# Three edits in a fused attention and expert kernel: low parts ahead of sums, the last gate inside the activations, six casts on another engine

## The chip, the cores and the metric

The kernel runs on the 8 cores of one Trainium2 chip. Every core runs the same program on its own 14 of the 112 query positions of all 16 batches; the contexts and all weights are read in full by every core, and nothing is exchanged between cores. The metric is the device time in microseconds of the slowest core. The profiled execution shown is that of the slowest core (core 1).

## The reference

```
x  = x + attention(layernorm(x), ctx)        # x (16, 112, 256), ctx (16, 375, 256), 16 heads of 16
x  = x + ffn(layernorm(x))                   # 8 experts, hidden width 1024

attention: softmax(q k^T / 4) v w_out + b_out, k and v projected from ctx
ffn:  gate = relu(x gW1^T + gb1) gW2^T + gb2 ;  g = mean of gate over the batches      # one g (8) per query position
      W1 = sum_e g[e] eW1[e] ;  b1 = g eb1 ;  W2 = sum_e g[e] eW2[e] ;  b2 = g eb2
      y = relu(x W1^T + b1) W2^T + b2
```

All in float32. The gates g differ by query position, so a mixed weight is never built: the kernel runs every expert and scales either its input (first layer) or its output (second layer) by g[e].

## The kernel before

**Precision.** A float32 operand that TensorE is to read in its fast 32-bit form is split into a high part (a rounded copy) and a low part (the operand less its high part). A product is then three passes: high by high, high by low, low by high. So most operands cost one cast (the high part) and one subtraction (the low part) on ScalarE, VectorE (DVE in the rows) or GpSimd (POOL).

**Attention.** Keys are folded into the queries (`qt_parts`), so the scores of batch b are `qt` times the transposed context `ct` (L1065, 12 matmuls), their softmax weights (`probs`) are transposed on TensorE (L1106, 6), and the weights are multiplied with the context rows `cn` (L292 and L295, 18 in two kinds of passes). TensorE works in stages: stage s has the scores of batch s, the transposes of batch s-1 and the weighing of batch s-2. In stages 2 to 5 (`LATE_BATCHES`) it makes 8 further products (L1160), in front of the weighing, from which ScalarE and VectorE form the last rows of `qt_parts` (`unit_high` L596, `unit_low` L799). Every engine's order is written out by hand; engines meet at semaphores only.

What stands in stage s on the other engines:
- VectorE: the two row maxima of batch s (L781); in stages 2 to 5 two `unit_low`; the cast of the context of batch s+2, `context_high` (L777), which waits for its DMA and for the scores of batch s; in stages 2 to 5 the two `sums_out` of batch s-2 (L794, adds the two parts of a weighing) and then `probs_low` of batch s-1 (L786), in the other stages `probs_low` first.
- ScalarE: the cast of the context rows of batch s-1 (L552), the exponential of the first half of batch s (L564), in stages 2 to 5 two `unit_high` and the second exponential, `probs_high` of batch s-1 (L571), in the other stages the second exponential last.
- GpSimd: `context_low` of batch s+2 (L496), then `context_rows_low` of batch s (L501).
- SyncE issues the loads. That of the transposed context b waits for `context_low` of batch b-2, whose buffer it overwrites (L413).

What TensorE waits for in a stage: the scores for `context_low` (L1086) and, in stages 3 to 6, for a `unit_low` (L1090); the further products (L1221) and the transposes of batch b (L1099) for `probs_low` of the batch before; the transposes in stages 2 to 5 also for the first `unit_low` of the stage (L1103); the weighing for `sums_out` of the batch before (L1115).

**Experts.** 30 weight chunks (2 are done otherwise) pass through a ring of four buffers: load, high part on ScalarE (`chunk_high`, L583), low part on GpSimd or VectorE (L540, L983), products on TensorE (L307). The first layer accumulates all experts into `banks[A_BANKS]` over scaled inputs. Its sums get relu and are split into `ht_parts`. The second layer takes the experts in four pairs of four chunks. The product of an expert is scaled by its gate and added to `y_t` (`add_expert`, two VectorE instructions, L1032 and L1038); the last expert is done in two halves, and the last half ends the kernel together with its store.

Of the kernel before, what the change touches and what calls it, by code (L numbers as in the profile page):

```python
# [71 lines left out]
LOW_BY_POOL = (2, 3, 4)  # L72
PW = 2 * D
# [18 lines left out]
def build(nc, x, ctx_t, ctx_n, wq, wkt, wv, wo, bo, gw1, gb1, small, gb2, eb, w1, w2, out):  # L92
    with ExitStack() as stack:
# [106 lines left out]

        recip_rep = Region(at_gated, late.at).take("recip_rep", [P, 2, TOK], F32)
# [54 lines left out]
        qt_mm, qt_high, qt_low = sem("qt_mm"), sem("qt_high"), sem("qt_low")  # L256
        ct_first_act, ct_first_dve, ct_high, ct_low, cn_high, cn_low = sem("ct_first_act"), sem("ct_first_dve"), sem("ct_high"), sem("ct_low"), sem("cn_high"), sem("cn_low")
# [17 lines left out]
        h_mm, h_done, ht_high, ht_low = sem("h_mm"), sem("h_done"), sem("ht_high"), sem("ht_low")  # L275
        y_mm, y_mult, y_done, out_stored = sem("y_mm"), sem("y_mult"), sem("y_done"), sem("out_stored")
# [188 lines left out]
        def _(pool):  # L465
# [24 lines left out]
            def context_low(b):  # L490
                if b == 0:
                    pool.wait_ge(ct_first_act, 1)
                    pool.wait_ge(ct_first_dve, 1)
                else:
                    pool.wait_ge(ct_high, b)
                pool.tensor_tensor(ct_of(b)[:, 1], ct_raw_of(b), ct_of(b)[:, 0], ALU.subtract)\  # L496
                    .then_inc(ct_low, 1)
# [47 lines left out]
        def _(act):  # L545
# [81 lines left out]
            for s in range(2, B + 1):  # L627
                if 1 <= s - 1 < B - 1:
                    context_rows_high(s - 1)
                if s < B:  # L630
                    exp(s, 0)
                if s in LATE_BATCHES:
                    unit_high(late_unit(s, 0))
                    unit_high(late_unit(s, 1))
                    exp(s, 1)
                if 0 <= s - 1 < B:
                    probs_high(s - 1)
                if s < B and s not in LATE_BATCHES:
                    exp(s, 1)
                if s == B - 1:  # L640
                    context_rows_high(s)
                if s == B:
                    chunk_high(FIRST)
                    act.wait_ge(rw_done, 1)
                    act.activation(recip_parts[:, 0], recip_wide[:], ACT.Copy).then_inc(rw_high, 1)
                if s == 9:
                    act.wait_ge(wo_step, 1)
                    act.activation(wo_sb[:, :, C], wo_sum[:], ACT.Copy, scale=1.0 / C).then_inc(wo_step, 1)
                    act.activation(wo_neg[:], wo_sum[:], ACT.Copy, scale=-1.0 / C).then_inc(wo_step, 1)
                if s == 12:  # L650
                    act.wait_ge(x_aggr, TT)
                    act.activation(x_neg[:], x_mean[:, :, 0], ACT.Copy, scale=-1.0).then_inc(x_negated, 1)
                if s in (10, 11):
                    k = s - 10
                    act.wait_ge(wo_step, 3)
                    act.activation(wo_sb[:, k, 0:C], wo_sb[:, k, 0:C], ACT.Identity, bias=wo_neg[:, k:k + 1]).then_inc(wo_cent, 1)
                if s in (12, 13):
                    t = s - 12
                    act.wait_ge(x_negated, 1)
                    act.activation(x_sb[:, t], x_sb[:, t], ACT.Identity, bias=x_neg[:, t:t + 1]).then_inc(xb_cent, 1)  # L660
# [28 lines left out]

            for k in range(IT):  # L690
                tokens_gated_high(1, k)
# [5 lines left out]
            for n in range(FIRST + WPARTS, NCHUNK):  # L697
                if 4 <= n - 2 < E:
                    tokens_gated_high(n - 2)
                chunk_high(n)  # L700

# [7 lines left out]
        def _(dve):  # L709
# [92 lines left out]
            dve.tensor_reduce(pair_rows[:], block_rows[:].rearrange("p (r m) -> p m r", m=2), AX_X, ALU.add).then_inc(pairs_set, 1)  # L802
            dve.wait_ge(x_loaded[0], 16)
# [38 lines left out]
            for s in range(2, B + 1):  # L842
# [7 lines left out]
                if s + 2 < B:  # L850
                    context_high(s + 2)
                if s == 2:

                    dve.tensor_reduce(at_position[:], ident[0:ROWS, 0:ROWS].rearrange("p (j t) -> p t j", j=HH), AX_X, ALU.add)\
                        .then_inc(position_set, 1)

# [14 lines left out]
                if s in LATE_BATCHES:  # L871
                    for k in range(IT):
                        sums_out(s - 2, k)
# [10 lines left out]
                for k in range(IT):  # L884
                    if s not in LATE_BATCHES:
                        sums_out(s - 2, k)
# [91 lines left out]

            def chunk_lows(start, end):
# [47 lines left out]
            def add_expert(e, tiles=slice(0, IT), wait=None):  # L1027
# [3 lines left out]
                scaled = banks[:, y_bank(e, tiles.start), tiles.start * TOK:tiles.stop * TOK].rearrange("p (k t) -> p k t", k=count)  # L1031
                dve.tensor_tensor(scaled.rearrange("p k (b t) -> p (k b) t", b=B), scaled.rearrange("p k (b t) -> p (k b) t", b=B),  # L1032
# [7 lines left out]
            for pair in range(PAIRS):  # L1040
# [5 lines left out]
                if pair < PAIRS - 1:  # L1046
                    add_expert(2 * pair + 1)
            for k in range(IT):
# [4 lines left out]
        def _(pe):  # L1053
# [277 lines left out]
            def second_layer(pair, i, c):  # L1331
# [4 lines left out]
                if i == 0:  # L1336
                    pe.wait_ge(*chunk_low(n))
                    pe.wait_ge(ht_low, c + 1)
                if c == 0 and k == 0:
# [6 lines left out]
                for m in range(2):  # L1346
                    last = tile_three(pe, banks[:, y_bank(e, k), k * TOK:k * TOK + TOK], lambda a: w_parts[:, slot(n), a, m, at:at + P],
                                      lambda b: ht_parts[:, 2 * c + m, b], first=c == 0 and m == 0 and (k == 0 or e == E - 1),
# [81 lines left out]
```

## Time and profile before

| | before |
|---|---|
| median of 3 runs | 197.01 us (196.88 to 197.42) |
| profiled execution, device time | 198.2 us |
| its span, slowest core (core 1) | 196.5 us |
| spans of cores 0 to 7 | 195.1, 196.5, 194.9, 194.3, 194.1, 194.6, 194.5, 195.6 us |
| granted TensorE clock | 1.000 on core 1, 0.997 or more on all |
| TensorE busy | 188.3 us (96%) |
| VectorE, ScalarE, GpSimd busy | 124.8, 97.7, 118.4 us (64%, 50%, 60%) |
| DMA queue q1 | 54.9% of 16 engines' span |

The busy shares are of the whole span. The attention stages last to about 95 us, a serial middle part to about 110 us, and the experts' layers from there to 193.5 us. A span is counted from the first to the last instruction of a core; the device time of this execution is 1.7 us above its slowest core's span. A row of a timeline gives the start, the duration, engine, line, operation, destination and sources, count, and in brackets how long the engine stood idle before it and what ended that.

### The profile page before, as it was taken

What the parts mean: (1) busy time and instruction counts of PE and PEld (TensorE: products, weight loads), DVE (VectorE), ACT (ScalarE), POOL (GpSimd) and SP (SyncE); (2) the same over time, 40 slices, a digit from 0 to 9 for tenths busy, and PEclk for the clock granted to TensorE, in tenths of its full rate; (3) what the DMA queues carried; (4) which work ended last, traced back from release to release, by engine and by line L of the source; (5) the groups of instructions that cost most, each with busy time, mean ns of one, the idle gap of its engine ahead of it and who ended that gap; (6) DMA issues with size and microseconds to landing.
All of it is one profiled execution on the core that took longest, in us unless ns stands there. A gap on an engine that the chain in (4) does not pass through costs nothing.

```text
span 196.5 us, 3830 instructions; the slowest of 8 cores (194.1 to 196.5 us)
## 1 busy us (share of the span) xinstructions
PE 188.3 (96%) x1502; PEld 177.4 (90%) x1502; DVE 124.8 (64%) x232; ACT 97.7 (50%) x181; POOL 118.4 (60%) x76
## 2 busy tenths in 40 slices
PE   6989989999999979999999999999999999999993
PEld 6977778889998879999769999999999999999993
DVE  1776898884996897777645699719013463453623
ACT  2157857764635746768661255744445533344200
POOL 4068396785996997865863189976584443333400
PEclk9999999999999999999999999999999999999999
DMA  5925567868589889940262300773977675662001
GB/s 114 276 84 158 158 152 185 223 137 256 140 207 285 248 191 291 284 176 2 63 173 90 107 0 11 213 210 98 327 214 218 191 216 170 188 208 103 3 0 47
DMA packets 13362, 31.52 MB, mean 160 GB/s; under 512 B 1632, under 2 KB 6688, under 8 KB 13344
## 3 DMA queue, kind: packets, MB, share of 16 engines
q1 hardware_dynamic: 13072, 31.15, 54.9%
q8 instruction: 12, 0.20, 0.4%
q10 hardware_dynamic: 272, 0.13, 0.3%
q14 instruction: 6, 0.05, 0.1%
HBM read 31.04 MB, written 0.23 MB: 159 GB/s over the span
## 4 chain that ended last, share of the span: by engine, by line
PE 70%; DVE 9%; DMA 8%; POOL 6%; ACT 3%; issue 2%; POOLq 0%
PE banks L307 41%; DMA ct_raw<-in_ctx_t 8%; PE banks L1065 7%; PE banks L1131 4%; POOL ct_parts L496 3%; PE banks L292 3%; PE banks L1280 3%; PE banks L1106 2%; DVE ct_parts L777 2%; DVE qt_parts L799 2%; POOL cn_parts L501 2%; DVE ut L794 2%; PE banks L295 2%; PE banks L1160 1%; PE banks L1235 1%
## 5 line engine op out<-in xcount | busy, mean ns | idle before, releaser
L540 POOL TENSOR_TENSOR w_parts<-raw,w_parts 128x1024 fp32r<-128x1024 f32 x20 | 48.7, 2446 | 31.8 <-ACT w_parts L583 27.1
L583 ACT ACTIVATE w_parts<-raw 128x1024 fp32r<-128x1024 f32 x30 | 31.8, 1059 | 31.7 <-PE banks L307 29.0
L307 PE MATMUL banks<-ht_parts,w_parts 128*128 128x224 f32 x384 | 43.0, 274 | 0.0
L307 PEld LDWEIGHTS banks<-ht_parts,w_parts 128*128 128x128 f32 x384 | 43.0, 192 | 0.0
L496 POOL TENSOR_TENSOR ct_parts<-ct_raw,ct_parts 128x752 fp32r<-128x752 f32 x15 | 27.2, 1816 | 21.6 <-DVE ct_parts L777 13.7
L307 PE MATMUL banks<-gated_parts,w_parts 128*128 128x224 f32 x336 | 38.2, 275 | 0.0
L307 PEld LDWEIGHTS banks<-gated_parts,w_parts 128*128 128x128 f32 x336 | 37.8, 192 | 0.1
L1065 PE MATMUL banks<-ct_parts,qt_parts 128*112 128x376 f32 x180 | 34.1, 336 | 0.6 <-DVE qt_parts L799 0.6
L1065 PEld LDWEIGHTS banks<-ct_parts,qt_parts 128*112 128x112 f32 x180 | 30.3, 175 | 1.4 <-DVE qt_parts L799 0.8
L292 PE MATMUL banks<-pt_parts,cn_parts 128*128 128x448 f32 (+1 forms) x90 | 30.8, 389 | 0.0
L501 POOL TENSOR_TENSOR cn_parts<-cn_raw,cn_parts 128x768 fp32r<-128x768 f32 x15 | 28.0, 1865 | 4.2 <-ACT cn_parts L552 4.2
L983 DVE TENSOR_TENSOR w_parts<-raw,w_parts 128x1024 fp32r<-128x1024 f32 x10 | 12.3, 1229 | 21.3 <-ACT w_parts L583 21.3
L564 ACT ACTIVATE probs<-banks,minus_max 112x375 f32<-112x375 f32 x32 | 18.4, 576 | 13.4 <-DVE minus_max L781 13.3
L295 PE MATMUL banks<-pt_parts,cn_parts 128*128 128x224 f32 (+1 forms) x90 | 19.3, 269 | 0.0
L295 PEld LDWEIGHTS banks<-pt_parts,cn_parts 128*128 128x128 f32 (+1 forms) x90 | 17.1, 190 | 0.8
L292 PEld LDWEIGHTS banks<-pt_parts,cn_parts 128*128 128x128 f32 (+1 forms) x90 | 15.9, 190 | 1.8 <-issue 1.3
L794 DVE TENSOR_REDUCE ut<-banks 128x224 f32<-128x448 f32 x30 | 17.2, 615 | 0.0
L552 ACT ACTIVATE cn_parts<-cn_raw 128x768 fp32r<-128x768 f32 x15 | 12.7, 847 | 8.6 <-DMA cn_raw<-in_ctx_n 8.4
L777 DVE CAST ct_parts<-ct_raw 128x752 fp32r<-128x752 f32 x14 | 12.0, 854 | 7.3 <-DMA ct_raw<-in_ctx_t 7.3
L781 DVE TENSOR_REDUCE minus_max<-banks 112x1 f32<-112x375 f32 x32 | 16.2, 540 | 0.4 <-PE banks L1065 0.4
L786 DVE TENSOR_TENSOR pt_parts<-banks,pt_parts 128x672 fp32r<-128x672 f32 x16 | 13.6, 852 | 2.2 <-ACT pt_parts L571 2.1
L571 ACT ACTIVATE pt_parts<-banks 128x672 fp32r<-128x672 f32 x16 | 11.7, 729 | 4.5 <-PE banks L1106 4.5
(123 smaller groups left out, 204.2 us busy)
## 6 DMA issues: line engine op xcount, KB each, us to landing
raw<-in_w SPq DMA_DIRECT2D x30, 512.0 KB, 4.5
cn_raw<-in_ctx_n SPq DMA_DIRECT2D x15, 384.0 KB, 5.4
ct_raw<-in_ctx_t SPq DMA_DIRECT2D x15, 375.0 KB, 6.1
z_raw<-in_w SPq DMA_DIRECT2D x2, 512.0 KB, 8.2
cn_last_raw<-in_ctx_n SPq DMA_DIRECT2D x1, 384.0 KB, 5.5
ct_third_raw<-in_ctx_t SPq DMA_DIRECT2D x1, 375.0 KB, 7.9
wq_raw<-in_wq SPq DMA_DIRECT2D x1, 256.0 KB, 4.4
wk_raw<-in_wkt SPq DMA_DIRECT2D x1, 256.0 KB, 4.7
```

The source lines that it names most:

```text
L292: return pe.matmul(banks[:, bank, 0:2 * width], left(0), right.rearrange("p a t -> p (a t)"), start=first, stop=last)
L295: return pe.matmul(banks[:, bank, 0:width], left(1), right[:, 0], start=False, stop=False)
L307: mm = pe.matmul(out_ap, left(a), right(b), start=first and n == 0, stop=last and n == len(PASSES) - 1, skip_group_check=True)
L496: pool.tensor_tensor(ct_of(b)[:, 1], ct_raw_of(b), ct_of(b)[:, 0], ALU.subtract)\
L501: pool.tensor_tensor(cn_of(b)[:, 1], cn_raw_of(b), cn_of(b)[:, 0], ALU.subtract)\
L540: pool.tensor_tensor(w_parts[:, slot(n), 1], raw[:, slot(n)], w_parts[:, slot(n), 0], ALU.subtract)\
L564: act.activation(probs[:, b % 2, half, 0:NKV], banks[0:ROWS, score_bank(b, half), 0:NKV], ACT.Exp, bias=minus_max[:, b, half:half + 1], ac ...
L583: act.activation(w_parts[:, slot(n), 0], raw[:, slot(n)], ACT.Copy).then_inc(w_high, 1)
L777: dve.tensor_copy(ct_of(b)[:, 0], ct_raw_of(b)).then_inc(ct_high, 1)
L781: dve.tensor_reduce(minus_max[:, b, half:half + 1], banks[0:ROWS, score_bank(b, half), 0:NKV], AX_X, ALU.max, negate=True).then_inc(max_do ...
L794: dve.tensor_reduce(ut[:, k, b, :], banks[:, u_bank(b, k), 0:4 * ROWS].rearrange("p (a r) -> p r a", a=2), AX_X, ALU.add)\
L1065: mm = pe.matmul(banks[0:ROWS, score_bank(b, half), 0:KVE], qt_parts[:, i, k, b, half * ROWS:half * ROWS + ROWS], ct_of(b)[:, j, k, :], st ...
```

## The change

- In stages 2 to 5 VectorE does `probs_low` of batch s-1 ahead of the two `sums_out`, as in the other stages. The reduction that makes `at_position` moves from stage 2 to the start of the program, after `pair_rows`.
- In stages 6 to 11 the cast of the transposed context of batch s+2 (8 to 13) is an activation on ScalarE after the second exponential. It waits for the same DMA and the same scores. GpSimd waits for a semaphore of its own (`ct_high_act`) for these.
- The gate of the last expert goes inside its activations: in the second layer's first pair VectorE multiplies relu of the hidden sums by that gate in place (`last_hidden_scaled`, four instructions), ScalarE makes the high parts `ht_last` (`last_hidden_high`, four, between chunks of the second pair's end), and VectorE the low parts (`last_hidden_low`, four, at the end of the second pair). TensorE reads `ht_last` for the last expert, and waits for `last_low`. The multiplication (L1032) in front of the last expert's two additions goes.

```diff
+CAST_BY_ACT = (8, 9, 10, 11, 12, 13)
+        ht_last = Region(at_gated, late.at).take("ht_last", [P, HT, 2, TOK], F32R)
...
# GpSimd, context_low(b)
+                elif b in CAST_BY_ACT:
+                    pool.wait_ge(ct_high_act, CAST_BY_ACT.index(b) + 1)
                 else:
-                    pool.wait_ge(ct_high, b)
+                    pool.wait_ge(ct_high, b - sum(1 for i in CAST_BY_ACT if i < b))
...
# ScalarE, stage s
                 if s < B and s not in LATE_BATCHES:
                     exp(s, 1)
+                if s + 2 in CAST_BY_ACT:
+                    act.wait_ge(*ct_arrived(s + 2))
+                    act.wait_ge(sc_mm[1], s + 1)
+                    act.activation(ct_of(s + 2)[:, 0], ct_raw_of(s + 2), ACT.Copy).then_inc(ct_high_act, 1)
...
+            def last_hidden_high(i):
+                act.wait_ge(last_scaled, i + 1)
+                act.activation(ht_last[:, 2 * i:2 * i + 2, 0, :],
+                               banks[:, A_BANKS[i], 0:2 * TOK].rearrange("p (j t) -> p j t", j=2), ACT.Copy).then_inc(last_high, 1)
...
                 chunk_high(n)
+                if S * E + 8 <= n < S * E + 8 + PC:
+                    last_hidden_high(n - S * E - 8)
...
# VectorE, stage s
-                if s + 2 < B:
+                if s + 2 < B and s + 2 not in CAST_BY_ACT:
                     context_high(s + 2)
-                if s == 2:
-
-                    dve.tensor_reduce(at_position[:], ...
...
-                if s in LATE_BATCHES:
-                    for k in range(IT):
-                        sums_out(s - 2, k)
                 if 0 <= s - 1 < B:
                     probs_low(s - 1)
...
                 for k in range(IT):
-                    if s not in LATE_BATCHES:
-                        sums_out(s - 2, k)
+                    sums_out(s - 2, k)
...
+            def last_hidden_scaled(i):
+
+                pre = banks[:, A_BANKS[i], 0:2 * TOK].rearrange("p (q t) -> p q t", t=NT)
+                dve.wait_ge(h_mm, ST)
+                dve.wait_ge(ht_low, i + 1)
+                dve.scalar_tensor_tensor(out=pre, in0=pre, scalar=0.0,
+                                         in1=gate_rep[:, E - 1].unsqueeze(1).to_broadcast([P, 2 * B, NT]), op0=ALU.max, op1=ALU.mult)\
+                    .then_inc(last_scaled, 1)
+
+            def last_hidden_low(i):
+                dve.wait_ge(last_high, i + 1)
+                dve.tensor_tensor(ht_last[:, 2 * i:2 * i + 2, 1, :], banks[:, A_BANKS[i], 0:2 * TOK].rearrange("p (j t) -> p j t", j=2),
+                                  ht_last[:, 2 * i:2 * i + 2, 0, :], ALU.subtract).then_inc(last_low, 1)
...
# VectorE, add_expert
+                if e == E - 1:
+                    need(dve, y_done, e)
+                    dve.tensor_tensor(y_t[:, tiles], scaled, y_t[:, tiles], ALU.add).then_inc(y_done, 1)
+                    return
...
+                if pair == 0:
+                    for i in range(PC):
+                        last_hidden_scaled(i)
+                if pair == 1:
+                    for i in range(PC):
+                        last_hidden_low(i)
...
# TensorE, second_layer
+                if e == E - 1:
+                    pe.wait_ge(last_low, c + 1 if k == 1 else PC)
...
-                                      lambda b: ht_parts[:, 2 * c + m, b], ...
+                                      lambda b: (ht_last if e == E - 1 else ht_parts)[:, 2 * c + m, b], ...
```

VectorE in stages 2 and 3, before (`minus_max` is a row maximum, `qt_parts` a `unit_low`, `ct_parts` the cast, `ut` the two sums, `pt_parts` a `probs_low`):

```order
L781 TENSOR_REDUCE minus_max<-banks 112x1 x2
L799 TENSOR_TENSOR qt_parts<-banks,qt_parts 128x2x9x28 x2
L777 CAST ct_parts<-ct_raw 128x752
L854 TENSOR_REDUCE at_position<-ident 112x14
L794 TENSOR_REDUCE ut<-banks 128x224 x2
L786 TENSOR_TENSOR pt_parts<-banks,pt_parts 128x2x3x112
L781 TENSOR_REDUCE minus_max<-banks 112x1 x2
L799 TENSOR_TENSOR qt_parts<-banks,qt_parts 128x2x9x28 x2
L777 CAST ct_parts<-ct_raw 128x752
L794 TENSOR_REDUCE ut<-banks 128x224 x2
L786 TENSOR_TENSOR pt_parts<-banks,pt_parts 128x2x3x112
```

and in the changed kernel (its own line numbers):

```order
L798 TENSOR_REDUCE minus_max<-banks 112x1 x2
L816 TENSOR_TENSOR qt_parts<-banks,qt_parts 128x2x9x28 x2
L794 CAST ct_parts<-ct_raw 128x752
L803 TENSOR_TENSOR pt_parts<-banks,pt_parts 128x2x3x112
L811 TENSOR_REDUCE ut<-banks 128x224 x2
L798 TENSOR_REDUCE minus_max<-banks 112x1 x2
L816 TENSOR_TENSOR qt_parts<-banks,qt_parts 128x2x9x28 x2
L794 CAST ct_parts<-ct_raw 128x752
L803 TENSOR_TENSOR pt_parts<-banks,pt_parts 128x2x3x112
L811 TENSOR_REDUCE ut<-banks 128x224 x2
```

The low part now stands directly behind the cast, the sums directly in front of the next stage's row maxima, and `at_position` is gone from the stage.

ScalarE from the second exponential of stage 6 to that of stage 7, before (`cn_parts` is the cast of context rows, `pt_parts` a `probs_high`):

```order
L564 ACTIVATE probs,sums<-banks,minus_max 112x375
L552 ACTIVATE cn_parts<-cn_raw 128x768
L564 ACTIVATE probs,sums<-banks,minus_max 112x375
L571 ACTIVATE pt_parts<-banks 128x2x3x112
L564 ACTIVATE probs,sums<-banks,minus_max 112x375
```

and in the changed kernel, with the cast behind each second exponential:

```order
L570 ACTIVATE probs,sums<-banks,minus_max 112x375
L649 ACTIVATE ct_parts<-ct_raw 128x752
L558 ACTIVATE cn_parts<-cn_raw 128x768
L570 ACTIVATE probs,sums<-banks,minus_max 112x375
L577 ACTIVATE pt_parts<-banks 128x2x3x112
L570 ACTIVATE probs,sums<-banks,minus_max 112x375
L649 ACTIVATE ct_parts<-ct_raw 128x752
```

The cast of batch 8 now stands between the exponentials of batches 6 and 7, in front of the context rows of batch 6.

## Rows read from the trace of the kernel before

**Rows 1.** Span and granted clock of core 5.
```profile
core 5: 194.6 us, clock 1.000
```

**Rows 2.** Timeline of TensorE, core 1, stages 2 to 4, 6, 11 and 12.
```profile
25.71 0.74 PE L1106 MATMUL banks<-ident,probs 112*128 112x112 f32 x6
26.22 2.28 PE L1065 MATMUL banks<-ct_parts,qt_parts 128*112 128x376 f32 x12
29.14 0.71 PE L1160 MATMUL banks<-q_pairs,wk_raw 32*128 32x252 f32 x8 [0.64 <-DVE pt_parts L786]
...
31.78 0.74 PE L1106 MATMUL banks<-ident,probs 112*128 112x112 f32 x6
32.29 2.29 PE L1065 MATMUL banks<-ct_parts,qt_parts 128*112 128x376 f32 x12
34.51 0.71 PE L1160 MATMUL banks<-q_pairs,wk_raw 32*128 32x252 f32 x8
...
43.03 2.27 PE L1065 MATMUL banks<-ct_parts,qt_parts 128*112 128x376 f32 x12
45.14 0.74 PE L1106 MATMUL banks<-ident,probs 112*128 112x112 f32 x6
...
69.90 0.77 PE L1106 MATMUL banks<-ident,probs 112*128 112x112 f32 x6 [1.03 <-DVE pt_parts L786]
...
74.46 0.74 PE L1106 MATMUL banks<-ident,probs 112*128 112x112 f32 x6
```

**Rows 3.** Chain that ended last, core 1: start, duration, instruction.
```profile
26.03 0.87 DVE ct_parts L777
...
27.17 1.06 DVE ut L794 x2
28.23 0.76 DVE pt_parts L786
28.99 0.47 DVE minus_max L781
...
34.71 0.67 ACT probs L564 x2
35.38 0.49 ACT qt_parts L596
...
35.89 0.52 DVE qt_parts L799
...
36.49 0.67 DVE qt_parts L799
37.16 0.47 DVE ct_parts L777
```

**Rows 4.** Timeline of ScalarE, core 1, stage 2.
```profile
26.49 0.73 ACT L571 ACTIVATE pt_parts<-banks 128x672 fp32r<-128x672 f32 x1 [0.73 <-PE banks L1106]
```

**Rows 5.** Timeline of VectorE, core 1, stage 10 and end.
```profile
66.53 1.80 DVE L777 CAST ct_parts<-ct_raw 128x752 fp32r<-128x752 f32 x1 [0.58 <-DMA ct_raw<-in_ctx_t]
...
193.54 0.40 DVE L1032 TENSOR_TENSOR banks<-banks,gate_rep 128x224 f32<-128x224 f32 x1 [1.19 <-PE banks L307]
```

**Rows 6.** Timeline of GpSimd, core 1, stage 10.
```profile
66.08 1.85 POOL L501 TENSOR_TENSOR cn_parts<-cn_raw,cn_parts 128x768 fp32r<-128x768 f32 x1
```

**Rows 7.** Costliest groups of the page, a cast on ScalarE.
```profile
L552 ACT ACTIVATE cn_parts<-cn_raw 128x768 fp32r<-128x768 f32 x15 | 12.7, 847 | 8.6 <-DMA cn_raw<-in_ctx_n 8.4
```

**Rows 8.** Timeline of VectorE, core 5, stage 13.
```profile
79.06 0.55 DVE L777 CAST ct_parts<-ct_raw 128x752 fp32r<-128x752 f32 x1 [1.16 <-DMA ct_raw<-in_ctx_t]
```

**Rows 9.** Timeline of TensorE, core 5, stage 14.
```profile
81.73 0.74 PE L1106 MATMUL banks<-ident,probs 112*128 112x112 f32 x6
```

**Rows 10.** Timeline of VectorE, core 7, stage 12.
```profile
76.44 0.55 DVE L777 CAST ct_parts<-ct_raw 128x752 fp32r<-128x752 f32 x1 [2.63 <-DMA ct_raw<-in_ctx_t]
```

**Rows 11.** Timeline of TensorE, core 7, stage 13.
```profile
77.90 0.77 PE L1106 MATMUL banks<-ident,probs 112*128 112x112 f32 x6 [0.42 <-DVE pt_parts L786]
```

**Rows 12.** Windows, core 1: stretch, length, busy PE, PEld, DVE, ACT, POOL, clock.
```profile
161.00:172.00 11.00, 11.00 (x101) 11.00 (x100) 5.15 (x7) 4.25 (x4) 5.09 (x3) 1.00 0.62 193
```

More of the change, by code:

```diff
@@ L256, in build @@
         qt_mm, qt_high, qt_low = sem("qt_mm"), sem("qt_high"), sem("qt_low")
+        ct_high_act = sem("ct_high_act")
         ct_first_act, ct_first_dve, ct_high, ct_low, cn_high, cn_low = sem("ct_first_act"), sem("ct_first_dve"), sem("ct_high"), sem("ct_low"), sem("cn_high"), sem("cn_low")
@@ L275, in build @@
         h_mm, h_done, ht_high, ht_low = sem("h_mm"), sem("h_done"), sem("ht_high"), sem("ht_low")
+        last_scaled, last_high, last_low = sem("last_scaled"), sem("last_high"), sem("last_low")
         y_mm, y_mult, y_done, out_stored = sem("y_mm"), sem("y_mult"), sem("y_done"), sem("out_stored")
@@ L802, in _ @@
             dve.tensor_reduce(pair_rows[:], block_rows[:].rearrange("p (r m) -> p m r", m=2), AX_X, ALU.add).then_inc(pairs_set, 1)
+            dve.wait_ge(ident_set, 1)
+            dve.tensor_reduce(at_position[:], ident[0:ROWS, 0:ROWS].rearrange("p (j t) -> p t j", j=HH), AX_X, ALU.add)\
+                .then_inc(position_set, 1)
             dve.wait_ge(x_loaded[0], 16)
@@ L849, in _ @@
                     unit_low(late_unit(s, 1))
-                if s + 2 < B:
+                if s + 2 < B and s + 2 not in CAST_BY_ACT:
                     context_high(s + 2)
-                if s == 2:
-                    dve.tensor_reduce(at_position[:], ident[0:ROWS, 0:ROWS].rearrange("p (j t) -> p t j", j=HH), AX_X, ALU.add)\
-                        .then_inc(position_set, 1)
                 if s == 8:
@@ L1347, in second_layer @@
                     last = tile_three(pe, banks[:, y_bank(e, k), k * TOK:k * TOK + TOK], lambda a: w_parts[:, slot(n), a, m, at:at + P],
-                                      lambda b: ht_parts[:, 2 * c + m, b], first=c == 0 and m == 0 and (k == 0 or e == E - 1),
+                                      lambda b: (ht_last if e == E - 1 else ht_parts)[:, 2 * c + m, b], first=c == 0 and m == 0 and (k == 0 or e == E - 1),
                                       last=c == PC - 1 and m == 1)
```

## The prediction

> **What bounds the kernel now.** I read the spans of the cores first, then TensorE's waits and timeline, then the chain that ended last, then the helpers' timelines around the edits. TensorE is busy for 96% of the span at full clock, so only what makes it stand, or what follows its last product, can move the time. Outside the front of the program it stands in three places.
>
> First, in stage 3 the further products wait 0.64 us for `probs_low` of batch 1 [rows 2]. In stages 2 to 5 a chain through VectorE and ScalarE runs at nearly TensorE's pace: row maximum, exponential, `unit_high`, `unit_low`, cast, sums, `probs_low`, next row maximum [rows 3].
>
> Second, from stage 6 on a stage of TensorE takes 74.46 - 69.90 = 4.56 us when nothing is late. On core 1 the five stages from 45.14 to 69.90 took 24.76 us, 1.96 more than 5 x 4.56 [rows 2]. The last of these losses is a chain: VectorE stands at the cast of batch 12 until its load lands at 66.5, the cast takes 1.80 us, and the low part that the transposes need stands behind it [rows 5, 2]. Core 5 never stands there, and its span of 194.6 [rows 1] is 1.9 us under core 1's 196.5. So the slowest core is the one whose loads come late.
>
> Third, after the last product VectorE multiplies for 0.40 us before it may add [rows 5].
>
> **The tail.** The last multiplication goes: 0.40 us and 0.02 for the step to the addition. Nothing lies beside it, so every core gains 0.42. In its place come four in-place multiplications and four low parts on VectorE, 448 elements each, and four activations on ScalarE. The multiplication that stays for seven experts has the same size as the new ones: two sums of 448 elements took 1.06 in the chain [rows 3], so I take 0.6 each, some 2.4 us at the end of the first pair and 2.4 at the end of the second. VectorE stands idle for 5.85 of 11 us there, ScalarE for 6.75 [rows 12]. What is queued behind them on VectorE is a chunk's low part. TensorE passes 101 products in 11 us [rows 12], so a pair of 96 takes 10.5 and its fourth chunk is wanted 7.8 us after its start. The low part now ends 1.3 (two additions' worth of `add_expert`) + 2.4 + 1.2 = 4.9 us after that start, 2.9 early. The load behind it is issued 2.4 later, and has the rest of a pair to land. Cost: nothing. Twice my price for the new instructions, 4.8 us, would outlast the 2.9 left by 1.9 us once per pair; no row here speaks for that, and no gain can come of them, as TensorE's products are the same number.
>
> **The low part ahead of the sums.** It is ready 1.06 us earlier, and `at_position` (the 0.27 between the cast's end at 26.90 and the sums at 27.17 [rows 3]) leaves the stage for a place where VectorE waits for the first load. The wait of 0.64 in stage 3 goes. But `probs_low` has a wait of its own, for `probs_high`. In stage 2 that ends at 26.49 + 0.73 = 27.22 [rows 4], after the cast's end at 26.90, and the sums used to fill this gap. Followed through with the durations of the chain [rows 3]:
> - Stage 2: `probs_low` 27.24 to 28.00, sums to 29.06, first row maximum of stage 3 to 29.53 (before 29.46).
> - Stage 3: exponential 0.67, `unit_high` 0.49, `unit_low` 0.52 and three steps of 0.02: 31.25. The transposes need it, so they start at 31.3, not 31.78 [rows 2]: 0.48 earlier. The second `unit_low` (0.08 + 0.67) ends at 32.0, and the next scores start at 32.05 (before 32.29): of the gain 0.24 is left.
> - The cast ends at 32.47. `probs_high` starts 0.78 after the transposes (26.49 - 25.71 [rows 2, 4]) and ends at 32.8. `probs_low` to 33.6, sums 34.65, row maximum 35.1 (before 34.69, where the chain has the exponential at 34.71 [rows 3]), first `unit_low` 36.85, second 37.6, scores 37.65. TensorE by itself would be there at 32.05 + 2.22 + 2.64 + 0.51 = 37.42, the three steps by [rows 2]. So the gain is gone: before, these scores started at 32.29 + 5.35 = 37.64.
> - One more such stage: the loop is now transposes to `probs_high` 0.78 + 0.73, `probs_low` 0.76, sums 1.06, maximum 0.47, exponential 0.67, `unit_high` 0.49, `unit_low` 0.52, steps 0.15: 5.63 us, against TensorE's own 5.35. The scores of stage 6 start at 43.25, before 43.03 [rows 2]: a loss of 0.22.
>
> So this edit gives 0.64 and takes 0.86. From both sides: if the low part's early end were all that counts it would be -0.64; if the gap opened fully in each of stages 3 to 5 it would be 3 x 0.28 - 0.24 = +0.6. I take +0.22, on all cores.
>
> **The casts on ScalarE.** Off VectorE go six casts, of 0.47 us when alone [rows 3] and up to 1.80 when GpSimd is at work: that one started at 66.53, GpSimd's subtraction ran from 66.08 to 67.93, and the cast ended 0.4 after it [rows 5, 6]. The Trainium skill ("SBUF — State Buffer", section "Who interferes with whom") says that whichever of a two-port VectorE operation and a GpSimd operation starts first holds the shared port pair, and the other blocks fully; the trace agrees. By that rule ScalarE's cast would never be stretched, which changes no term below, as it is the cast's place that counts.
>
> On ScalarE a cast takes 0.85 [rows 7]. The Trainium skill ("Perfetto Trace Analysis", section "Optimizing Scalar/DVE Operations") says that an operation with a VectorE performance mode is faster there than on ScalarE; the trace agrees, 0.47 against 0.85. By it the sum of this edit would be a loss of 0.38 per cast, if casts were on the path.
>
> What moves is who stands still when a load is late. VectorE no longer does in stages 6 to 11: `probs_low` follows the row maxima. ScalarE does, and behind it are the cast of context rows and the next exponential, which TensorE wants nearly a whole stage later. Per stage ScalarE has 2 x 0.67 + 0.73 + 0.85 + 0.85 = 3.8 of 4.56 us. So the 1.96 us of core 1 go, all that stage 6 to 11 lost.
>
> Against that, the cast now starts behind an exponential, a `probs_high` and another exponential (2.07) instead of behind the second row maximum (0.47): up to 1.6 us later when the load is there [rows 3, 4]. GpSimd's low part and the load two batches on follow it. Batches 14 and 15 are still cast by VectorE. On core 5 the cast of batch 15 stood for its load until 79.06 [rows 8]; 1.6 later it is 80.66, plus 0.47 and 0.76 for `probs_low` is 81.9, where the transposes start at 81.73 + 0.22 = 81.95 [rows 9]: just in time. On core 7 the load of batch 14 came so late that TensorE already stands 0.42 [rows 10, 11]. GpSimd's own queue, which was late there anyway, passes on half of the 1.6, so that core loses about 0.8 more there while it gets back what it lost earlier.
>
> How much that is in a timed run: the median is 197.01, the span of the slowest core then about 197.01 - 1.7 (the profiled run's 198.2 - 196.5) = 195.3. Core 5, which never stands, has 194.6 [rows 1]. So late loads cost some 0.7 us in a timed run, less than in the profiled one. Of these I expect 0.2 to come back in stages 12 and 13: -0.5. Bounds: -0.7, and on the other side + 1.6.
>
> **The sum.** -0.42 + 0.22 - 0.5 = -0.70. On the profiled execution's own time, with its late core 1: the slowest would then be core 7, 198.2 - 0.9 - 0.2 = 197.1. Against the median: 197.01 - 0.7 = **196.3 us**.
>
> **Rivals.**
> - *The stall only moves.* The loads of batches 14 and 15 come 0.8 to 1.6 us later, and VectorE still stands at them, so the slowest core keeps its 0.7. For it: core 7 stands there already [rows 11], core 5 is 0.05 from it. Against: stages 8 to 11 lost more than 12 and 13 on core 1. Time: 197.01 - 0.42 + 0.22 = 196.8.
> - *The stall grows (slower).* At the cast of batch 14 the full 1.6 us reaches TensorE on the core whose loads are slowest: 0.42 + 1.6 = 2.0 us stand in stage 13, in place of 0.7 in all. Time: 197.01 - 0.2 + 1.3 = 198.1. It decides as soon as a timed run's load takes as long as core 7's in the profile. Against: ScalarE's cast is 1.6 late only when nothing else was.
> - *The reorder keeps its gain.* If `probs_high` comes earlier than reckoned, because the transposes do, the 0.64 stays. Time: 197.01 - 0.42 - 0.64 - 0.5 = 195.4. Against: rows 4, where it is later than the cast's end.
>
> **How the numbers follow.** Forecast 0.45, the stall moves 0.28, grows 0.14, reorder keeps its gain 0.13. The forecast's own range is 195.9 to 196.7. A measurement of this kernel can't tell less than 0.3%, 0.6 us, from no change: 196.4 to 197.6. Faster by over that: three quarters of the forecast and nearly all of the last, 0.46. Within: the rest of the forecast and the moved stall, 0.39. Slower: 0.15. Range 195.4 to 197.4.
>
> **What the profile after would show.** Right: TensorE's transposes in stage 3 at about 31.3 and its scores of stage 6 some 0.2 us later relative to the start of stage 3 than before; VectorE idle in front of `probs_low` in stages 3 to 5 by about a third of a microsecond; no wait of the transposes for `probs_low` in stages 7 to 11; waits of VectorE for the context's load only in stages 12 and 13, longer than before; one addition of 0.39 behind the last product. Wrong: a wait of TensorE for `ct_parts` low parts or for an exponential in stages 7 to 12 would mean that ScalarE can't carry the casts; a wait in front of the last expert's products that the eight new instructions are not hidden; scores of stage 6 earlier than before that the loop was not closed.

## The result and the profile after

The changed kernel took **197.59 us** in the median of 20 runs, the kernel before 197.02 in as many. The ratio is 1.0043, with a 95% interval of 1.0029 to 1.0058: slower by 0.6 to 1.1 us. The forecast was 196.3, with a range of 195.4 to 197.4: the time lies outside, and the sign is the other one. On the chip of runs 9 and 10 below the clock of cores 4 to 7 was 0.83 to 0.96 in every execution, with the kernel before too, so those two runs are compared by the largest span of cores 0 to 3.

Spans of the profiled execution (198.25 us), by core:

```profile
core 0: 194.2 us, clock 1.000
core 1: 195.3 us, clock 1.000
core 2: 196.5 us, clock 1.000
core 3: 196.3 us, clock 1.000
core 4: 195.1 us, clock 1.000
core 5: 195.2 us, clock 0.998
core 6: 194.6 us, clock 1.000
core 7: 194.2 us, clock 1.000
```

The slowest core is no longer core 1 but core 2. First the early stages, since they are alike on all cores. TensorE's timeline on core 1, to be held against [rows 2]:

```profile
31.80 0.77 PE L1141 MATMUL banks<-ident,probs 112*128 112x112 f32 x6 [0.43 <-DVE qt_parts L816]
...
37.79 0.77 PE L1141 MATMUL banks<-ident,probs 112*128 112x112 f32 x6 [0.46 <-DVE qt_parts L816]
...
43.77 0.77 PE L1141 MATMUL banks<-ident,probs 112*128 112x112 f32 x6 [0.42 <-DVE qt_parts L816]
```

The wait of 0.64 us for `probs_low` ahead of stage 3's further products [rows 2] is gone. In its place the transposes of each of the stages 3, 4 and 5 wait for the `unit_low` of the same stage. The transposes of stages 2 to 6 start 5.96, 5.99, 5.98 and 2.67 us apart (25.84 to 46.44), 20.60 in all; before they were 6.07, 5.35, 5.39 and 2.62 apart, 19.43. That is **+1.17 us, on all eight cores** within 0.05. The two starts of before on core 1 that [rows 2] leave out:

```profile
37.13 0.74 PE L1106 MATMUL banks<-ident,probs 112*128 112x112 f32 x6
...
42.52 0.74 PE L1106 MATMUL banks<-ident,probs 112*128 112x112 f32 x6
```

What links one stage to the next is the chain of waits. One turn of it on core 1 (start, duration, instruction):

```profile
31.80 0.78 PE banks L1141 x6
32.58 0.02 issue
32.60 0.74 ACT pt_parts L577
33.35 0.02 issue
33.37 0.86 DVE pt_parts L803
34.23 1.06 DVE ut L811 x2
35.29 0.47 DVE minus_max L798
35.76 0.02 issue
35.78 0.03 ACT probs L570
35.81 0.43 issue
36.24 0.02 ACTq L90
36.26 0.19 ACT probs L570
36.45 0.49 ACT qt_parts L602
36.94 0.02 issue
36.96 0.69 DVE qt_parts L816
37.65 0.14 issue
37.79 0.78 PE banks L1141 x6
```

Transposes, high part, low part, both sums, row maximum, exponential, `unit_high`, `unit_low`, and the next transposes: a closed loop of 5.99 us. TensorE's own work of a stage is 5.35, so it stands for the difference. VectorE, which had work in this place before (the sums, [rows 3]), now stands ahead of the low part:

```profile
33.37 0.86 DVE L803 TENSOR_TENSOR pt_parts<-banks,pt_parts 128x672 fp32r<-128x672 f32 x1 [0.67 <-ACT pt_parts L577]
34.15 1.15 DVE L811 TENSOR_REDUCE ut<-banks 128x224 f32<-128x448 f32 x2
35.21 0.99 DVE L798 TENSOR_REDUCE minus_max<-banks 112x1 f32<-112x375 f32 x2
36.96 1.27 DVE L816 TENSOR_TENSOR qt_parts<-banks,qt_parts 128x504 fp32r<-128x504 f32 x2 [0.76 <-ACT qt_parts L602]
```

At the end of the program (VectorE, core 1) a single instruction follows the last product where two did [rows 5], and the new instructions of the last expert's hidden activations stand between additions:

```profile
161.86 2.22 DVE L995 SCALAR_TENSOR_TENSOR banks<-banks,gate_rep 128x448 f32<-128x448 f32 x4
...
172.58 2.21 DVE L1001 TENSOR_TENSOR ht_last<-banks,ht_last 128x448 fp32r<-128x448 f32 x4
...
192.81 0.39 DVE L1059 TENSOR_TENSOR y_t<-banks,y_t 128x224 f32<-128x224 f32 x1 [1.62 <-PE banks L311]
```

They cost TensorE nothing. The windows of core 1, in the columns of [rows 12], have VectorE busy for 2.28 us more and TensorE without a gap:

```profile
161.00:172.00 11.00, 11.00 (x101) 11.00 (x100) 7.43 (x11) 5.82 (x8) 5.62 (x3) 1.00 0.65 195
```

Between stages 6 and 11 the casts are on ScalarE, 0.83 to 0.84 us each, and no core's transposes wait in stages 7 to 11. On core 2 they wait later, in stage 14, behind VectorE's cast of batch 15 in stage 13 (first row VectorE, second TensorE), and core 3 waits 0.50 us at the same place:

```profile
82.14 0.55 DVE L794 CAST ct_parts<-ct_raw 128x752 fp32r<-128x752 f32 x1 [2.64 <-DMA ct_raw<-in_ctx_t]
```
```profile
83.61 0.77 PE L1141 MATMUL banks<-ident,probs 112*128 112x112 f32 x6 [0.63 <-DVE pt_parts L803]
```

The account closes on both cores to 0.1 us. Core 1: its transposes of stage 2 start 0.13 later, the early stages cost 1.17, the 1.96 of late loads [rows 2] are gone, the tail gives 0.42: -1.08, and the span went from 196.5 to 195.3. Core 2: 0.06 earlier, 1.17 more, 0.42 less, and two waits of 0.63 and 0.20 that it did not have: +1.52, and the span went from 194.9 to 196.5.

### The profile page after: what moved, and what is told of

Same layout as the page of the kernel before. It is cut to its first block, busy times and chain, and to the rows that moved or that the text cites. A ratio compares the mean times of both kernels' runs of the same rounds, so it can differ in the third digit from the quotient of the medians.

```text
span 196.5 us, 3845 instructions; the slowest of 8 cores (194.2 to 196.5 us)
## 1 busy us (share of the span) xinstructions
PE 188.7 (96%) x1502; PEld 177.6 (90%) x1502; DVE 122.8 (62%) x232; ACT 103.3 (53%) x191; POOL 118.6 (60%) x76
## 4 chain that ended last, share of the span: by engine, by line
PE 65%; DVE 9%; DMA 8%; POOL 8%; ACT 5%; issue 3%; ACTq 0%; POOLq 0%
PE banks L311 41%; DMA ct_raw<-in_ctx_t 8%; PE banks L1100 5%; POOL ct_parts L502 4%; PE banks L1166 4%; PE banks L1315 3%; PE banks L1141 3%; POOL cn_parts L507 3%; DVE ut L811 3%; DVE pt_parts L803 3%; ACT pt_parts L577 3%; PE banks L1195 2%; PE banks L296 1%; DVE qt_parts L816 1%; PE banks L1270 1%
## 5 line engine op out<-in xcount | busy, mean ns | idle before, releaser
L546 POOL TENSOR_TENSOR w_parts<-raw,w_parts 128x1024 fp32r<-128x1024 f32 x20 | 49.8, 2498 | 30.7 <-ACT w_parts L589 26.0
L311 PE MATMUL banks<-ht_parts,w_parts 128*128 128x224 f32 x336 | 37.8, 275 | 0.0
L311 PEld LDWEIGHTS banks<-ht_parts,w_parts 128*128 128x128 f32 x336 | 37.7, 192 | 0.0
L1141 PE MATMUL banks<-ident,probs 112*128 112x112 f32 x96 | 12.0, 261 | 2.1 <-DVE qt_parts L816 1.3
L1141 PEld LDWEIGHTS banks<-ident,probs 112*128 112x128 f32 x96 | 10.1, 140 | 3.9 <-issue 3.0
```

Of the source, the lines that this page charges most:

```text
L311: mm = pe.matmul(out_ap, left(a), right(b), start=first and n == 0, stop=last and n == len(PASSES) - 1, skip_group_check=True)
L546: pool.tensor_tensor(w_parts[:, slot(n), 1], raw[:, slot(n)], w_parts[:, slot(n), 0], ALU.subtract)\
L1141: last = pe.transpose(banks[:, 4 + half, c * ROWS:c * ROWS + ROWS], probs[:, b % 2, half, c * P:c * P + P], ident[0:ROWS, 0:ROWS])
```

## The experiments

Theory A: the order in stages 2 to 5 makes the closed loop, and its length over 5.35 is what is paid. Theory B: the casts on ScalarE, or the loads behind them, cost the time. The time of each run is the median of all its executions; ratios are to the kernel before on the same chip, with a 95% interval. The expectations reckon from 197.0 us for the kernel before; on the chips of runs 1 to 8 it took 196.70, so the ratios are what to compare.

**1. The order alone.** The kernel before, with this one edit:

```
-                if s in LATE_BATCHES:
-                    for k in range(IT):
-                        sums_out(s - 2, k)
...
                 for k in range(IT):
-                    if s not in LATE_BATCHES:
-                        sums_out(s - 2, k)
+                    sums_out(s - 2, k)
```

> The kernel before with only the low part ahead of the sums in stages 2 to 5 (at_position stays in stage 2, casts and gate as before). Theory A, the closed loop (transposes, probs_high, probs_low, sums, row maximum, exponential, unit_high, unit_low, transposes: 5.98 us a stage in the changed kernel's trace against TensorE's 5.35): each of stages 3 to 5 takes 5.98 us, TensorE waits 0.4 us for the first unit_low in each, no wait of 0.64 for probs_low; from the transposes of stage 2 to those of stage 6 20.6 us, before 19.4; time 197.0 + 1.2 = 198.2. Theory B, the casts (what was lost was lost to loads of batches 14 and 15 that come later): this kernel keeps the casts, so 197.0 or, with the 0.64, 196.4.

Measured: 197.59 us, ratio **1.0049** (1.0033 to 1.0066). The steps between the transposes add up to 20.59 us, and the three waits for `unit_low` are there. This edit alone makes the kernel as slow as the whole change does, within the intervals. Stage 2 takes 5.96 us here too, with `at_position` still in it.

**2. The gate alone.** The kernel before, with the last gate inside the last expert's hidden activations (all parts of the diff with `last_scaled`, `last_high`, `last_low`, and the single addition).

> The kernel before with only the last expert's gate inside its activations. Theory A and B both: 0.42 us gained at the end on every core and nothing else moved, 196.6. A third theory, C, that the eight VectorE and four ScalarE instructions push a chunk's low part into TensorE's way: a wait in front of L307's products in the second layer, and 197.0 or above.

Measured: 196.29 us, ratio **0.9981** (0.9970 to 0.9993), which is 0.37 us less. The early steps are those of before, and no product of the second layer waits on any core, so the third theory of this expectation (its own C, not the one of run 5) falls.

**3. The casts alone.** The kernel before, with `CAST_BY_ACT` and what reads it.

> The kernel before with only the casts of batches 8 to 13 on ScalarE. Theory A: VectorE no longer stands at loads in stages 6 to 11, TensorE doesn't stand in stages 7 to 11, but can stand by 0.2 to 0.6 us in stages 13 and 14 on the cores with the slowest loads; 196.7 to 197.1. Theory B: the later loads cost more than the stalls that went, 197.4 or above, with waits of 0.5 us and more for probs_low in stages 13 and 14 on several cores.

Measured: 196.61 us, ratio **0.9999** (0.9978 to 1.0020): no gain or loss above about 0.4 us. No transposes of stages 7 to 16 wait, on any core of the profiled execution, and yet the time is that of before. The spans are 193.5 to 194.8 us all the same: the transposes of stage 2 start between 24.75 (core 0) and 25.96 us (core 1), and from there to the end every core takes 168.8 to 169.0.

**4. The old order in the changed kernel.** The edit of run 1 backwards:

```
+                if s in LATE_BATCHES:
+                    for k in range(IT):
+                        sums_out(s - 2, k)
                 if 0 <= s - 1 < B:
                     probs_low(s - 1)
...
                 for k in range(IT):
-                    sums_out(s - 2, k)
+                    if s not in LATE_BATCHES:
+                        sums_out(s - 2, k)
```

> The changed kernel with the sums ahead of the low part again in stages 2 to 5 (at_position at the start, casts on ScalarE and gate as changed). Theory A: stages 4 and 5 take 5.35 again, the stage 3 wait for probs_low is 0.64 - 0.27 = 0.37; 197.0 - 0.42 - 0.27 - 0.2 = 196.1. Theory B: as slow as the changed kernel, 197.4 to 197.6.

Measured: **195.83 us**, ratio **0.9960** (0.9947 to 0.9973), with run 6 the lowest of all. TensorE on core 0:

```profile
36.29 0.74 PE L1145 MATMUL banks<-ident,probs 112*128 112x112 f32 x6
...
41.68 0.74 PE L1145 MATMUL banks<-ident,probs 112*128 112x112 f32 x6
```

The steps are 5.83, 5.34, 5.39 and 2.62: 19.18. So theory A stands, in both directions, and B falls: with casts and gate as in the changed kernel the time is below before.

**5. The row maximum ahead of the sums.** Is it the loop's length, or the place of the low part itself (theory C)? In the changed kernel:

```
-                if s < B:
+                if s < B and s - 1 not in LATE_BATCHES:
                     row_max(s, 0)
...
+                if s in LATE_BATCHES:
+                    row_max(s + 1, 0)
                 for k in range(IT):
                     sums_out(s - 2, k)
```

> The changed kernel, except that in stages 2 to 5 VectorE takes the next stage's first row maximum right behind the low part of the probabilities, and the two sums of the contexts after it. Theory A (in the changed kernel stages 2 to 5 run at a closed loop of 5.99 us: transposes, high part, low part, the two sums, row maximum, exponential, unit's high and low part, next transposes): the sums (1.06 us) leave the loop, 5.99 - 1.06 = 4.93 us is below TensorE's own 5.35, so the transposes of stages 3, 4 and 5 come 5.3 to 5.5 us apart, TensorE waits under 0.1 us ahead of the further products and the time is 0.991 to 0.995 of the kernel before (195.0 to 195.8 us), at or below the 195.83 of the old order. Theory C (it is the low part's place behind a later high part that costs, whatever stands behind it, since VectorE idles 0.67 us ahead of it in each stage): the idle time stays and is paid, the spacing stays near 6.0 and the time is 1.003 to 1.005 of the kernel before.

Measured: 196.14 us, ratio 0.9972 (0.9952 to 0.9992). VectorE stands even longer ahead of the low part, 1.03 us, and yet the steps are shorter by half a microsecond (core 0):

```profile
38.25 0.86 DVE L803 TENSOR_TENSOR pt_parts<-banks,pt_parts 128x672 fp32r<-128x672 f32 x1 [1.03 <-ACT pt_parts L577]
39.02 0.54 DVE L798 TENSOR_REDUCE minus_max<-banks 112x1 f32<-112x375 f32 x1
39.48 1.15 DVE L811 TENSOR_REDUCE ut<-banks 128x224 f32<-128x448 f32 x2
40.54 0.54 DVE L798 TENSOR_REDUCE minus_max<-banks 112x1 f32<-112x375 f32 x1
40.99 1.26 DVE L816 TENSOR_TENSOR qt_parts<-banks,qt_parts 128x504 fp32r<-128x504 f32 x2
```

Theory C falls. But the steps are 5.50, 5.50, 5.50 and 2.62, not 5.35: 19.12, against 19.18 with the old order, and I had expected less. The timelines of the same core in the next turn show a second loop, through the bank that the first sum reads (first three rows VectorE, then TensorE):

```profile
43.75 0.86 DVE L803 TENSOR_TENSOR pt_parts<-banks,pt_parts 128x672 fp32r<-128x672 f32 x1 [1.04 <-ACT pt_parts L577]
44.53 0.54 DVE L798 TENSOR_REDUCE minus_max<-banks 112x1 f32<-112x375 f32 x1
44.98 1.15 DVE L811 TENSOR_REDUCE ut<-banks 128x224 f32<-128x448 f32 x2
```
```profile
42.21 0.74 PE L1143 MATMUL banks<-ident,probs 112*128 112x112 f32 x6
...
44.83 0.74 PE L1143 MATMUL banks<-ident,probs 112*128 112x112 f32 x6
45.74 0.44 PE L296 MATMUL banks<-pt_parts,cn_parts 128*128 128x448 f32 x1 [0.18 <-DVE ut L811]
```

The weighing at 45.74 starts 0.14 us after the first sum ends (44.98 and half of the pair's 1.15 with the overlap of 0.08: 45.60). Transposes 0.78, high part 0.76 with its step, low part 0.86, maximum 0.46, first sum 0.54, step 0.14 and, in the turn before, the 1.97 from that product (40.24) to the next transposes (42.21) make 5.51. The product at 45.74 stands in stage 6, where it is late as well: directly behind the transposes, as in run 6, it would have started 0.4 us earlier. So the step from the transposes of stage 6 to those of stage 7 is 4.91 to 4.96 us on the eight cores of this run, and 4.54 to 4.56 in run 4. By the steps up to stage 7 this order takes 24.06 us on core 0, the old one of run 4 23.74, the kernel before 23.97. The time missed what was expected (0.991 to 0.995) by these two: the stages at 5.50 and the 0.4 in stage 6.

**6. One sum on each side of the low part.** In the changed kernel:

```
+                if s in LATE_BATCHES:
+                    sums_out(s - 2, 0)
                 if 0 <= s - 1 < B:
                     probs_low(s - 1)
...
                 for k in range(IT):
-                    sums_out(s - 2, k)
+                    if s not in LATE_BATCHES or k:
+                        sums_out(s - 2, k)
```

> The changed kernel, except that in stages 2 to 5 one of the two sums stands ahead of the low part and the other behind it. Theory A: the loop has one sum of 0.53 us in it, 5.99 - 0.53 = 5.46 us, just over TensorE's own 5.35: the transposes come 5.4 to 5.6 us apart, VectorE idles 0.1 to 0.2 us ahead of the low part, and the time is 0.995 to 0.998 of the kernel before (195.8 to 196.3 us). Theory C: with some idle time left ahead of the low part, about half of the loss stays, 1.000.

Measured: 195.95 us, ratio **0.9963** (0.9941 to 0.9984). The steps are 5.52, 5.46, 5.45 and 2.65, 19.07 to 19.11 in all on the eight cores. The loop, forecast at 5.46 by taking one sum out of it, has that length in the second and third step; the first is 0.06 longer, which is not explained. VectorE has a gap of 0.14 us between the first sum's end and the low part (core 1, 32.16 to 32.30), as expected. TensorE on core 0:

```profile
36.47 0.77 PE L1144 MATMUL banks<-ident,probs 112*128 112x112 f32 x6
...
41.92 0.77 PE L1144 MATMUL banks<-ident,probs 112*128 112x112 f32 x6
```

**7. As 5, with all casts on VectorE** (`CAST_BY_ACT = ()`).

> As the kernel with the row maximum ahead of the sums in stages 2 to 5, but with all casts of the contexts on VectorE as in the kernel before. If the move of the casts is worth nothing (its run alone gave 0.9999, 0.9978 to 1.0020), the time is that of the kernel with the casts on ScalarE within 0.2 us. If the casts pay once the early stages are quicker (earlier stages make the loads of batches 10 to 13 later against their use), it is 0.3 to 0.8 us slower than that kernel, with a wait ahead of the scores of one of stages 11 to 14 on the cores whose loads are late.

Measured: 196.12 us, ratio 0.9969 (0.9951 to 0.9986), against 196.14 with the casts on ScalarE, on the same chip. In the profiled execution no transposes of stages 7 to 14 wait. With run 3 that makes two pairs in which the move of the casts gives nothing that can be told from zero.

**8. The position mask alone.** The kernel before, with the reduction of `at_position` ahead of the statistics.

> The kernel before, with one edit: the position mask's reduction (0.34 us) stands ahead of the first statistics on VectorE rather than in stage 2. It follows the start of the ident, which is there early, and the first stage waits for nothing of it. In the kernel with the old order and all else of the change the step from stage 2 to stage 3 was 5.83 us against 6.07 before, 0.24 shorter. If that 0.24 is this move, the transposes of stages 2 and 3 come 5.83 us apart here and the time is 0.9985 to 0.9992 of the kernel before (196.4 to 196.55 us); if the later stages take it back by waiting for their loads, the time is 1.000.

Measured: 196.41 us, ratio 0.9992 (0.9971 to 1.0013), not to be told from no change. The step of stage 2 is 5.77 to 5.85 us on the eight cores, against 6.05 to 6.10, and the wait ahead of the further products fell from 0.64 to 0.38. So 0.24 us go from the profile here; the changed kernel, whose stage 2 is bound by the loop, can't use them (5.96 us with the move, and 5.96 without it in run 1).

**9 and 10. Stage 2 by itself.** Both are the changed kernel with the old order in stages 3 to 5; in stage 2 run 9 splits the sums as run 6 does, and run 10 keeps the low part ahead of both.

```
+                if s in LATE_BATCHES:
+                    for k in range(1 if s == 2 else IT):
+                        sums_out(s - 2, k)
...
-                    sums_out(s - 2, k)
+                    if s not in LATE_BATCHES or s == 2 and k:
+                        sums_out(s - 2, k)
```

> The changed kernel, except that stages 3 to 5 have their sums ahead of the low part again (the order of before) and stage 2 has one sum ahead of the low part and one behind it. If a stage is the longer of TensorE's own work (5.35 to 5.39 us in stages 3 to 5 with the old order) and the loop of its order (5.52 us for the split in stage 2, by the run with the split everywhere), the steps between the transposes of stages 2 to 6 are 5.52, 5.35, 5.39 and 2.62 = 18.9 us, 0.27 less than with the old order everywhere (19.17), and the time is 0.9940 to 0.9960 of the kernel before (195.5 to 195.9 us), the quickest so far. If the 0.27 is taken back by later loads of the contexts, the time is that of the old order, 0.996, and the steps are as said but a wait of 0.2 to 0.9 us stands in stages 11 to 14.

> The changed kernel, except that stages 3 to 5 have their sums ahead of the low part again; stage 2 alone keeps the low part ahead of both sums. Theory A (the loop's length is what is paid): stage 2's step is 5.96 us as in the changed kernel, against 5.81 for the old order there with the mask's reduction moved, then 5.35, 5.39 and 2.62: 19.3 us, 0.15 more than with the old order everywhere, the time 0.996 to 0.998 of the kernel before (195.9 to 196.3 us), and the wait of 0.39 us ahead of the further products is gone for one of 0.42 ahead of the transposes. Theory D (the edit was right for stage 2, where TensorE waited for the low part, and wrong only in stages 3 to 5, where it did not): the step is 5.81 less the 0.39 wait, 5.42 us, the sum 18.8 and the time 0.994.

The largest span of cores 0 to 3 is 194.8 us with the kernel before (median of 11), **193.8** in run 9 (11), 194.05 in run 10 (8). The steps are 5.52, 5.53, 5.39, 2.62 in run 9, 19.06, and 5.96, 5.51, 5.39, 2.61 in run 10, 19.48. Theory D falls: also in stage 2, where TensorE did wait for the low part, the edit replaces one wait by another of about the same size (core 0 of run 10):

```profile
30.61 0.77 PE L1145 MATMUL banks<-ident,probs 112*128 112x112 f32 x6 [0.42 <-DVE qt_parts L816]
31.15 2.28 PE L1104 MATMUL banks<-ct_parts,qt_parts 128*112 128x376 f32 x12
33.48 0.71 PE L1199 MATMUL banks<-q_pairs,wk_raw 32*128 32x252 f32 x8
```

Both missed a term: stage 3, in the old order, takes 5.50 to 5.55 on the cores of these two runs, not 5.35. The last row shows it, as TensorE's products at 33.48 start 0.14 us after the low part of that stage ends (VectorE: start 32.49, 0.85 long). Where the transposes start right behind `unit_low`, the rest of VectorE's queue (second `unit_low`, cast, both sums, low part) is longer than TensorE's way to those products. So the split in stage 2 alone gains nothing over the split everywhere, 19.06 against 19.08.

## Why the prediction was wrong

Two terms of the sum failed. Forecast were -0.70 us, and the medians show +0.57, so 1.27 are to be explained: 0.74 lie in the reorder (+0.96 by run 1, forecast +0.22), 0.48 in the casts (-0.02 by run 3, forecast -0.5) and 0.05 in the tail.

**The larger one, which alone turns the sign, is the sum of the loop** in the part on the low part ahead of the sums. The mechanism was named there: a loop from transposes to transposes over three engines, longer than TensorE's own 5.35, with an idle VectorE ahead of the low part. It was sized 5.63 us; it measured 5.99. The terms:

| term | forecast | chain after |
|---|---|---|
| transposes and high part, with steps | 1.51 | 1.56 |
| `probs_low` | 0.76 | 0.86 |
| sums, row maximum, exponential, `unit_high` | 2.69 | 2.69 |
| `unit_low` | 0.52 | 0.69 |
| the steps from there on and between engines | 0.15 | 0.18 |
| in all | 5.63 | 5.98 |

Two terms make 0.27 of the 0.35. Both were read from a chain in which the instruction did something else [rows 3]. The low part's 0.76 is what it adds behind the sums on the same engine, end to end; started after idle time it lasts 0.86. The 0.52 of the first `unit_low` is the piece up to where the chain left it for the second one; TensorE waits for its end, 0.69, and 0.14 more for the step. The Trainium skill ("Perfetto Trace Analysis", section "Optimizing Scalar/DVE Operations") says of an instruction's data-access overhead that the profile shows about twice the time for which the engine is busy with it, since the half that acknowledges the write overlaps with the next instruction. The trace agrees in kind: the low part starts at 33.37, lasts 0.86, and the sums behind it start at 34.15, 0.08 before its end. So a duration within an engine's queue is not the one that another engine waits for.

An error of 0.35 in 5.6 is small; what it does is not, since only the excess over TensorE's own 5.35 is paid, and that went from 0.28 to 0.63. Against before, stages 3 and 4 lost 0.64 and 0.59 us, stage 5 lost 0.05, and stage 2, which had held the wait, gained only 0.11 (5.96 for 6.07): 1.17 in place of 0.22. My upper bound of +0.6 was built on the same 0.28, so it failed with it. The first turn shows it already: transposes of stage 3 were forecast at 31.3 (0.48 earlier) and came at 31.80 after a stage 2 that began 0.13 later.

Point by point:
- **The tail, -0.42: right.** One addition of 0.39 stands at the end, the eight instructions took 2.22 and 2.21 (2.4 each in the forecast) and delay nothing; the gate alone measured -0.37. (The prediction's test at twice that price counts 2.4 us twice: 4.9 + 2.4 = 7.3 is still 0.5 before the 7.8 at which the chunk is wanted.)
- **The reorder, +0.22: sign right, size wrong**, as above. The signs listed for it came (idle time ahead of `probs_low` in stages 3 to 5, 0.67 us where a third of one was forecast; scores of stage 6 later), but those scores came 1.26 us later relative to stage 3, not 0.2, and the waits of the transposes, 0.42 to 0.46 each, were not among the signs. The edit alone measured +0.96 (ratio 1.0049, 1.0033 to 1.0066), where the steps say 1.16.
- **The casts, -0.5: wrong; nothing measured, twice** (runs 3 and 7, each to about 0.4 us). The step that failed is the reckoning that late loads cost some 0.7 us in a timed run. In the profile the wait in stages 7 to 11 went as forecast, and core 1 got its 1.96 back. But a core with late loads there is an accident of one execution. In the profiled executions of the experiments waits of 0.6 to 0.9 us from stage 7 on stand on one core of runs 2, 6 and 8 each, and on none in runs 1, 3, 4, 5, 7, 9 and 10, whoever casts. The slowest core does stand above the others in timed runs: on the chip of runs 1 to 4 the largest span of the kernel before had a median of 195.0, the middle one 194.3. But run 3 has nearly that spread, up to 194.8, without a late load, from the start of stage 2 alone. By these numbers late loads cost about 195.0 - 194.8 = 0.2 us there, my estimate, so there was little for this edit to give back. That the stall only moves (rival 1) fits cores 2 and 3 behind the cast of batch 15. VectorE's waits for the load in stage 12 are longer on four of the eight cores only (mean 1.6 us, before 1.4), and how much moved and how much was never there is not settled.
- **The rivals.** The slower one came near the time, 198.1 against 197.6, by luck: its mechanism, the cast of batch 14 made late, is not the cause, as the casts alone cost nothing, and nothing waited in stage 13. The reorder keeping its gain is ruled out by run 1.
- **The sum.** The steps of the early stages and the tail give +1.17 - 0.42 = +0.75, with nothing for the casts; measured were +0.57 between the medians and 0.6 to 1.1 by the ratio's interval. The single edits give +0.96 - 0.37 - 0.02 = +0.57, each uncertain by 0.2 to 0.4 (the move of `at_position` adds nothing in this order, by run 8), so the two agree within what was measured.

Of the three edits one pays, one shows no effect, one costs more than the others give. The version without it, run 4, is faster than both kernels (195.83, 0.9960 of before).

## What to carry to other kernels

Where two engines run in turn at nearly the pace of a third, write down the closed loop from one start to the next of the same instruction, with the durations that each handover will have, before moving anything to relieve a wait: an instruction moved out of idle time (here the sums, which filled the wait for the high part) joins the loop in full. Take an instruction's whole duration, and the step, where another engine waits for its end, and the spacing only behind another one on its own engine; with 0.3 us of excess a stage, an error of 0.1 in a term decides. A stall of one profiled core is not a median's to give back: ask first how far the slowest core stands above the others in the timed runs, and how much of that is there in an execution without a stall.

## What was not expected of the hardware

The step from VectorE's end to TensorE's start is 0.14 us in every turn shown (37.65 to 37.79, 45.60 to 45.74, 33.34 to 33.48), against 0.02 between VectorE and ScalarE. And the steps of a loop repeat to 0.04 us over eight cores (19.07 to 19.11 in all on those of run 6) and over two kernels (20.58 to 20.60 in the changed kernel and in run 1), so that an effect of a tenth of a microsecond can be read from a profile that no timing of the whole kernel shows.
